# A graph layer with a routed feed-forward in three blocks: low parts written in place, the item bias on TensorE, the relu fused with the expert weight, and a new order

### What is the reference?

```python
# x [10000,128], adj [10000,10000] float32
h = item_feat @ W_item.T + b_item                    # [10000,128]
b = layernorm(x) @ W_user.T + b_user
x = x + relu(adj @ h + b)
z = layernorm(x)
top2 = top_k(z @ Wg + bg + bias, 2)                  # of 8 experts
combine = onehot(top2) * softmax(top2)               # [10000,8]
hid = relu(einsum('td,edh->teh', z, W1) + b1)        # 8 experts of width 256
x = x + einsum('ted,te->td', einsum('teh,ehd->ted', hid, W2) + b2, combine)
```

### What does the change do?

- The ring of raw chunks grows from 5 to 8. The low part is written over the raw chunk, so a place is free once TensorE has used the chunk; the separate ring of low parts is gone.
- `b_item` is added by one more matmul (two rows against ones, up to 512 columns) at the head of each of the 20 groups of `h`. ScalarE rounds straight from PSUM, and VectorE, no longer GpSimd, makes the low part.
- `relu(v + b1) * w` becomes `max(v, -b1) * w` in one VectorE instruction that reads PSUM, with `w` copied to SBUF by ScalarE. The missing `b1 * w` is sent through W2 once: 48 matmuls of 128 columns, added to `b2`.
- Layer 1 waits for its bank until the weighted value is made; the banks are three (four in the last block).
- x, xT, weights and small constants are loaded from ScalarE's queue; items and adjacency stay on SyncE's, items with the chunk of the same number.
- GpSimd makes 11 adjacency low parts instead of 4. Row tiles are 128 wide, the last one shorter, instead of 125. The slots of all steps are new; four lists (`WEIGH`, `SPLIT_HI`, `SPLIT_LO`, `LAYER2`) are given one by one.

```diff
-RING, LO_RING = 5, 4
-AHEAD_HI, AHEAD_LO = 4, 3
-
-ADJ_LOW_BY_POOL = (14, 51, 64, 85)
...
+RING, HI_RING = 8, 5
...
-H_BEFORE_HI = ((0, 1), (2,), (3,), (4,))
-H_BEFORE_LO = ((0, 1, 2), (3,), (4,))
-
-ADJ_BEHIND_ITEMS = {3: (0, 1), 4: (2,), 5: (3,), 6: (4,)}
-SMALLS = 10
-assert H_BEFORE_HI[-1][-1] == H_BEFORE_LO[-1][-1] == H_AHEAD - 1
-
-H_MADE = [4 * (g - H_AHEAD) + 2 for g in range(GROUPS)]
...
+AHEAD_HI, AHEAD_LO, H_AHEAD = 4, 3, 4
+H_BEFORE_HI = ((0,), (1,), (2,), (3,))
+H_BEFORE_LO = ((0,), (1,), (2, 3))
+H_MADE = [4 * (g - H_AHEAD) + 1 for g in range(GROUPS)]
+ITEMS_WITH = [max(0, 4 * g - 0) // CHUNKS[0][2] for g in range(GROUPS)]
+ADJ_LOW_BY_POOL = (32, 33, 35, 37, 48, 62, 63, 67, 75, 76, 84)
 
 ONE, TWO, TAIL_SLOT = TILES, 2 * TILES, 3 * TILES
-LOAD_X = [None, ONE + 16, ONE + 55]
-LOAD_XT = [55, ONE + 62, TWO + 19]
-X_BIAS = [68, ONE + 75, TWO + 55]
-X_STATS = [None, ONE + 36, ONE + 61]
-X_ROOT = [None, ONE + 36, ONE + 64]
-X_SHIFT = [21, ONE + 40, ONE + 65]
-X_NORM = [22, ONE + 42, ONE + 68]
-TURN_X = [33, ONE + 49, ONE + 72]
-XLN_LO = [43, ONE + 50, ONE + 75]
-USER = [48, ONE + 57, TWO + 20]
-
-X1 = [ONE + 1, TWO + 2, TAIL_SLOT + 1]
-TURN_X1 = [ONE + 2, TWO + 7, TAIL_SLOT + 2]
-X1_SHIFT = [ONE + 7, TWO + 11, TAIL_SLOT + 4]
-X1_NORM = [ONE + 8, TWO + 15, TAIL_SLOT + 4]
-TURN_LN = [ONE + 13, TWO + 21, TAIL_SLOT + 6]
-LN_LO = [ONE + 15, TWO + 26, TAIL_SLOT + 6]
-GATE = [ONE + 15, TWO + 29, TAIL_SLOT + 7]
-ROUTE_TOP = [ONE + 15, TWO + 31, TAIL_SLOT + 7]
-ROUTE_EXP = [ONE + 19, TWO + 38, TAIL_SLOT + 8]
-TURN_C = [ONE + 25, TWO + 45, TAIL_SLOT + 12]
-SPREAD = [ONE + 29, TWO + 49, TAIL_SLOT + 13]
-
-LAYER1 = [[ONE + i for i in (26, 27, 32, 33, 38, 42, 44, 48, 51, 53, 57, 59, 61, 65, 66, 72)],
-          [TWO + i for i in (32, 39, 51, 54, 70, 71, 76)] + [TAIL_SLOT + i for i in (2, 3, 4, 5, 6, 7, 8, 9, 10)],
-          [TAIL_SLOT + i for i in (11, 12, 13, 14, 18, 19, 22, 24, 25, 26, 27, 28, 32, 33, 34, 35)]]
-
-HIGH_BY_VECTOR = [(4, 6, 7, 10), (0, 3, 12, 14, 15), (1, 2, 4, 7, 9, 11, 12, 15)]
-LOW_BY_VECTOR = [(7, 8, 11), (3, 4), (0, 4, 6, 8, 11, 12, 13, 15)]
-
-
-def behind(b, k, chunks):
-
-    slots = LAYER1[b] + [LAYER1[b][-1] + 1 + i for i in range(chunks)]
-    return max(slots[k + chunks], SPREAD[b] + chunks)
-
-
-
-SPLIT_HI = [[behind(b, k, 1) for k in range(HC)] for b in range(BLOCKS)]
-SPLIT_LO = [[behind(b, k, 2 if k in LOW_BY_VECTOR[b] else 1) for k in range(HC)] for b in range(BLOCKS)]
-TO_LAYER2 = (4, 5, 7)
-LAYER2 = [[behind(b, k, TO_LAYER2[b]) for k in range(HC)] for b in range(BLOCKS)]
-RESULT = [LAYER2[b][-1] + 1 for b in range(BLOCKS)]
-STORE = [s + 2 for s in RESULT]
-SLOTS = STORE[-1] + 1
-
-
-
-W_LOAD = [14, 19] + [ONE + i for i in (7, 19, 24, 30, 44, 55)]
-W_SPLIT = [26, 31] + [ONE + i for i in (19, 23, 35, 37, 56, 57)]
-
-
-C_ID, C_WU, C_WG, C_B1, C_BU, C_IOTA, C_SIGN, C_BG, C_BIAS, C_END = 0, 128, 256, 264, 280, 281, 313, 314, 346, 378
-
-S_WI, S_BI, S_B2, S_B2_LOW, S_END = 0, 128, 256, 384, 512
-
-
-def build(nc, adjT, itemT, x, xT, w1, w2, consts, selector, start, outT):
+LOAD_SMALL, SMALLS, BIASES = 13, 33, ONE + 68
+LOAD_X = [15, ONE + 15, ONE + 50]
+LOAD_XT = [28, ONE + 60, TWO + 23]
...
+X1 = [ONE + 1, TWO + 0, TAIL_SLOT + 0]
+TURN_X1 = [ONE + 1, TWO + 5, TAIL_SLOT + 1]
+X1_SHIFT = [ONE + 4, TWO + 9, TAIL_SLOT + 4]
+X1_NORM = [ONE + 6, TWO + 11, TAIL_SLOT + 4]
+TURN_LN = [ONE + 8, TWO + 15, TAIL_SLOT + 7]
+LN_LO = [ONE + 17, TWO + 18, TAIL_SLOT + 9]
+GATE = [ONE + 15, TWO + 18, TAIL_SLOT + 18]
+ROUTE_TOP = [ONE + 15, TWO + 21, TAIL_SLOT + 24]
+ROUTE_EXP = [ONE + 17, TWO + 23, TAIL_SLOT + 33]
+TURN_C = [ONE + 23, TWO + 31, TAIL_SLOT + 34]
+SPREAD = [ONE + 26, TWO + 34, TAIL_SLOT + 35]
...
+W_LOAD = [57, 70] + [ONE + i for i in (15, 17, 31, 38, 40, 52)]
+W_SPLIT = [74] + [ONE + i for i in (12, 24, 30, 37, 43, 52, 57)]
...
+LAYER1 = [[ONE + i for i in (24, 25, 30, 34, 35, 41, 42, 46, 52, 53, 58, 64, 65, 71, 72)] + [TWO + 1],
+          [TWO + i for i in (28, 33, 42, 45, 50, 51, 57, 64, 65, 66, 77)] + [TAIL_SLOT + i for i in (2, 5, 6, 10, 18)],
+          [TAIL_SLOT + i for i in (27, 34, 35, 37, 39, 40, 41, 42, 47, 48, 49, 55, 58, 64, 65, 66)]]
...
+HIGH_BY_VECTOR = [(2, 3, 4, 7, 8), (0, 1, 2, 3, 7), ()]
+LOW_BY_VECTOR = [(1, 2, 8, 9), (2, 6), (0, 1, 4, 10, 12, 15)]
+RESULT = [TWO + 37, TAIL_SLOT + 36, TAIL_SLOT + 114]
...
+        with nc.sbuf_tensor("raw", [P, RING, SLOT_COLS], F32) as raw:
+            pass
+        adj_lo = sb("adj_lo", [P, RING, SLOT_COLS], F32R)
+        adj_hi = sb("adj_hi", [P, HI_RING, SLOT_COLS], F32R)
...
+        banks = [hid + [wgt], hid + [wgt], hid + [acc[0], wgt]]
+        bank_of = [banks[b][k % len(banks[b])] for b in range(BLOCKS) for k in range(HC)]
+
+        def place(ring, b, k):
+            return ring[:, (b * HC + k) % HR, 0:WIDTHS[b]]
+
+        def total_of(b, k):
+
+            return bank_of[b * HC + k][:, 0:WIDTHS[b]]
...
+            for c in range(CH):
+                for g in range(GROUPS):
+                    if ITEMS_WITH[g] == c:
                         load_items(g)
-                if s in W_LOAD:
-                    i = W_LOAD.index(s)
-                    if i == 0:
-
-                        sp.wait_ge(select_made, 1)
-                    if i == 3:
-
-                        sp.wait_ge(x1_ready, 1)
-                    if i >= 2:
-
-                        sp.wait_ge(w_lo_made, i - 1)
-                    sp.dma_start(w_raw[i], (w1, w2)[i % 2][:, quarter(i // 2)]).then_inc(w_loaded[i], 16)
-                for b in range(BLOCKS):
-                    if s == LOAD_X[b]:
-                        load_x(b)
-                    if s == LOAD_XT[b]:
-                        load_xT(b)
-                    if s == STORE[b]:
+                load_adj(c)
+                for b in range(BLOCKS - 1):
+                    if c == STORE_BEHIND[b]:
                         store(b)
+            store(BLOCKS - 1)
...
-                    pe.wait_ge(h_full, g - len(h_sums) + 1)
+                    pe.wait_ge(h_lo_made, g - len(h_sums) + 1)
                 pe.wait_ge(item_loaded[g % ITEMS], 16 * (g // ITEMS + 1))
-                for t in range(min(4, TILES - 4 * g)):
-                    mm = pe.matmul(h_sums[g % len(h_sums)][:, t * D:(t + 1) * D],
-                                   hid_sb[:, g % ITEMS, t * P:(t + 1) * P], wiT, start=True, stop=True)
-                mm.then_inc(h_made, 1)
+                h = h_sums[g % len(h_sums)]
+                n = min(4, TILES - 4 * g)
+                if g == 0:
+                    pe.wait_ge(bias_made, 3)
+                pe.matmul(h[:, 0:n * D].rearrange("p (t d) -> p t d", d=D), ones[:, :],
+                          bi_both[:, :].unsqueeze(1).broadcast_to([2, n, D]), start=True, stop=False)
+                for t in range(n):
+                    last = pe.matmul(h[:, t * D:(t + 1) * D], hid_sb[:, g % ITEMS, t * P:(t + 1) * P], wiT,
+                                     start=False, stop=(t == n - 1))
+                last.then_inc(h_made, 1)
...
+            def biases_through():
+                pe.wait_ge(b1_made, 1)
+                pe.wait_ge(w_lo_made, W_PIECES)
+
+                pe.wait_ge(combT_ready, 1)
+                for k in range(HC):
+                    at = slice(k * P, (k + 1) * P)
+                    last = product(turn_b[0:CR, 0:D], b1_hi[:, k, :], b1_lo[:, k, :], w2_hi[:, at], w2_lo[:, at],
+                                   start=(k == 0), stop=(k == HC - 1))
+                last.then_inc(b1_done, 1)
...
+            def load_w(i):
+                if i >= 2:
+
+                    act.wait_ge(w_lo_made, i - 1)
+                act.dma_start(w_raw[i], (w1, w2)[i % 2][:, quarter(i // 2)]).then_inc(w_loaded[i], 16)
+
+            def load_small():
+                act.dma_start(cst[:, :], consts).then_inc(const_loaded, 16)
+                act.dma_start(select_raw, selector).then_inc(select_loaded, 16)
+                act.dma_start(x1T[0:CR, 0, S_B2:S_END], start[0:CR, S_B2:S_END]).then_inc(b2_loaded, 16)
...
-            def relu_hidden(b, k):
-                act.wait_ge(hid_done, upto(b, HC, k))
-                if freed(relus, b, k) > 0:
-
-                    act.wait_ge(hid_ready, freed(relus, b, k))
-                act.activation(place(relus, b, k), place(sums, b, k), ACT.Relu,
-                               bias=b1[:, k:k + 1]).then_inc(pre_ready, 1)
...
+                    if s == SPREAD[b]:
+
+                        act.wait_ge(wgt_done, b + 1)
+                        if b > 0:
+
+                            act.wait_ge(hid_ready, b * HC)
+                        copy(wgt_sb[:, 0:w], wgt[:, 0:w]).then_inc(wgt_ready, 1)
...
-            def h_lo_part(g):
-                n = min(4, TILES - 1 - 4 * g)
-                pool.wait_ge(h_hi_made, g + 1)
-                pool.tensor_tensor(h_lo[:, 4 * g:4 * g + n, :].rearrange("p t d -> p (t d)"),
-                                   h_full_at[g % len(h_full_at)][:, 0:n * D],
```

(205 more changed lines are left out.)

215 lines of the change are left out of this document (113 added, 102 removed).

### Where does the old version spend its time?

How to read it: one execution, slowest core, us unless ns; L and a number is a source line. 1 busy time by engine, 2 the same in 40 slices (tenths; PEclk the granted TensorE clock), 3 DMA queues, 4 the chain that set the end, 5 groups by cost and what they waited for, 6 DMA issues and landing times.

```text
span 270.4 us, 3814 instructions; the slowest of 8 cores (261.3 to 270.4 us)
## 1 busy us (share of the span) xinstructions
PE 235.2 (87%) x1226; PEld 197.0 (73%) x1226; DVE 210.5 (78%) x360; ACT 170.3 (63%) x244; POOL 117.7 (44%) x78
## 2 busy tenths in 40 slices
PE   3587989499594999989998699899998999989994
PEld 2587979498483878778777588777676788757882
DVE  0588777688864797799598589679799877897994
ACT  1454648656464575798587556866778466746660
POOL 0585447995010041794873332000325007646661
PEclk9979999889889599999999799999999999999999
DMA  6999999958999988989988789999998700000001
GB/s 133 304 316 305 263 320 307 327 175 248 273 223 313 309 212 256 327 264 308 284 285 241 254 224 302 308 329 289 311 320 253 267 3 0 1 0 2 38 0 38
DMA packets 20233, 60.37 MB, mean 223 GB/s; under 512 B 2239, under 2 KB 3964, under 8 KB 20214
## 3 DMA queue, kind: packets, MB, share of 16 engines
q1 hardware_dynamic: 20214, 60.14, 72.7%
HBM read 59.49 MB, written 0.64 MB: 222 GB/s over the span
## 4 chain that ended last, share of the span: by engine, by line
DMA 38%; PE 28%; DVE 19%; issue 7%; ACT 6%; SPq 1%; POOL 1%; DVEq 0%; ACTq 0%
DMA raw<-adjT_dram 34%; DVE adj_lo L764 8%; PE acc L435 6%; PE acc L436 6%; PE acc L437 6%; ACT adj_hi L585 4%; DMA hid_sb<-itemT_dram 3%; DVE adj_lo L902 2%; PE hid L448 2%; DVE raw L890 2%; ACT pre L619 1%; DVE adj_hi L898 1%; DVE hid_sb L890 1%; PE wgt L448 1%; PE hid L437 1%
## 5 line engine op out<-in xcount | busy, mean ns | idle before, releaser
L585 ACT ACTIVATE adj_hi<-raw 128x1000 fp32r<-128x1000 f32 (+1 forms) x108 | 106.9, 997 | 67.6 <-DMA raw<-adjT_dram 57.2
L764 DVE TENSOR_TENSOR adj_lo<-raw,adj_hi 128x1000 fp32r<-128x1000 f32 (+1 forms) x94 | 121.9, 1314 | 33.9 <-ACT adj_hi L585 28.2
L435 PE MATMUL acc<-adj_hi,h_hi 128*128 128x500 f32 (+1 forms) x234 | 88.1, 377 | 2.4 <-DVE adj_lo L764 2.4
L436 PE MATMUL acc<-adj_lo,h_hi 128*128 128x500 f32 (+1 forms) x234 | 85.0, 363 | 0.0
L437 PE MATMUL acc<-adj_hi,h_lo 128*128 128x500 f32 (+1 forms) x234 | 84.5, 361 | 0.0
L698 POOL TENSOR_TENSOR hid_lo<-hid_sb,hid_hi 128x500 fp32r<-128x500 f32 (+1 forms) x27 | 38.0, 1418 | 44.2 <-ACT hid_hi L585 32.1
L435 PEld LDWEIGHTS acc<-adj_hi,h_hi 128*128 128x128 f32 x234 | 46.2, 198 | 10.3 <-issue 3.3
L437 PEld LDWEIGHTS acc<-adj_hi,h_lo 128*128 128x128 f32 x234 | 45.9, 196 | 6.3
L436 PEld LDWEIGHTS acc<-adj_lo,h_hi 128*128 128x128 f32 x234 | 46.1, 197 | 4.7
L723 POOL TENSOR_TENSOR adj_lo<-raw,adj_hi 128x1000 fp32r<-128x1000 f32 x4 | 12.1, 3024 | 35.6 <-PE acc L437 27.2
L704 POOL TENSOR_TENSOR h_lo<-pre,h_hi 128x512 fp32r<-128x512 f32 (+1 forms) x14 | 23.0, 1649 | 7.7 <-ACT h_hi L585 7.7
(11 more groups left out here) (123 smaller groups left out, 321.3 us busy)
## 6 DMA issues: line engine op xcount, KB each, us to landing
raw<-adjT_dram SPq DMA_DIRECT2D x97, 500.0 KB, 5.9
hid_sb<-itemT_dram SPq DMA_DIRECT2D x19, 256.0 KB, 7.6
x1T<-w_dram SPq DMA_DIRECT2D x4, 256.0 KB, 6.0
xT_sb<-w_dram SPq DMA_DIRECT2D x4, 256.0 KB, 6.8
x_rows<-x_dram SPq DMA_DIRECT2D x2, 250.0 KB
xT_sb<-xT_dram SPq DMA_DIRECT2D x2, 250.0 KB, 5.6
raw<-adjT_dram SPq DMA_DIRECT2D x2, 250.0 KB, 4.5
raw<-adjT_dram SPq DMA_DIRECT2D x1, 375.0 KB, 3.6
```

The source lines that it names most:

```text
L435: pe.matmul(out, hi, m_hi, start=start, stop=False)
L436: pe.matmul(out, hi, m_lo, start=False, stop=False)
L585: return act.activation(out, in_, ACT.Copy)
L764: last = dve.tensor_tensor(adj_lo[:, c % LO_RING, 0:n], raw[:, c % RING, 0:n], adj_hi[:, c % RING, 0:n], ALU.subtract)
```

### How fast was the old version?

| | before |
|---|---|
| time, three runs | 272.14 us (271.74 to 276.6) |
| profiled execution, slowest core | 270.4 us (cores 261.3 to 270.4) |
| PE (TensorE) busy | 235.2 us, 87% |
| DVE (VectorE) busy | 210.5 us, 78% |
| ACT (ScalarE) busy | 170.3 us, 63% |
| POOL (GpSimd) busy | 117.7 us, 44% |
| DMA moved | 60.37 MB, mean 223 GB/s |
| chain that ended last | DMA 38%, PE 28%, DVE 19%, issue 7%, ACT 6% |
| relu by ACT, L619, blocks 0 and 1 | 17.8 us |
| low part of `h` by POOL, L704 | 23.0 and 11.4 us |

### What happened to the run time?

The kernel now needs 4.8% more time.

The changed kernel is slower: 286.6 us (282.84 to 287.34) against 274.37 us of the kernel before in the same comparison. The ratio of after to before is 1.0476, with a 95% interval of 1.0412 to 1.0539. The forecast was 264 us.

A forecast was written before the change was run, and what follows sets the result against it. TensorE and the adjacency stream were taken to bind together. 272 - 9 (waits) - 4 (clock) - 3 (tail) + 4.6 (bias matmuls) + 4 (b1 matmuls) = 264.6 us, called 264 for the freed engines; range 256 to 273 us.

The forecast's parts named there:

- What bounds the kernel: Whole kernel: TensorE and the adjacency stream bind together; time taken off ScalarE and GpSimd is mostly off the path.
- The bias matmul at 0.23 us: Groups of h: twenty bias matmuls at 0.23 us each, the distance of neighbouring 500-column matmuls, add 4.6 us.
- Nine of TensorE's 15.6 us of waits come back: First 95 us: of PE's waits for items, low normalised x and the gate's columns, 15.6 us, 9 us return.
- Four us from the clock: From 72 to 95 us: PE's clock of 0.78 costs 5 us of work, of which about 4 return.
- Three us from the tail: Behind the last tile: fewer block 1 chunks left and a shorter layer 1 to layer 2 chain save 3 us.
- The b1 matmuls at 4 us of 3 to 11: 48 narrow b1 matmuls cost 3 to 11 us on TensorE, some filling waits; 4 us taken.
- The way it was said to end slower: Stream is PE's all along: added 8 to 15 us paid in full, about 280 us; slower by over 2%: 0.11.
- Its other half: Last block, in the slower case: layer 1, its banks held until the expert weights exist, idles 3 us more.

### Why was the prediction wrong?

**The main cause.** The change gave TensorE 12.2 us more work in block 0: twenty bias matmuls at 0.61 us each. Idle time took only part of it. Without them (and without `b_item` in `h`) the kernel took 277.17 us, 1.022 of the kernel before instead of 1.048, so they are about half of the loss. The two other causes: low parts of the adjacency that GpSimd makes during the router steps block VectorE (1.8%), and 48 narrow matmuls for b1 take 2.84 us (1.1%). With all three taken out (and so with neither bias computed) the kernel took 270.45 us against 272.59 us of the kernel before, 0.994 of it, so the rest of the change costs no time net.

**What bounds the kernel: right.** The prediction said that TensorE and the stream bind together and that time taken off ScalarE and GpSimd is mostly off the path. Both became some 17 us less busy, and the time rose. Between 20 and 70 us the two bounds can be seen to change places: with the bias matmuls PE is busy 50.00 of 50 us, without them 43.70 us at a DMA share of 0.98.

**The bias matmul at 0.23 us: the step that failed.** The prediction priced it by the distance of two neighbouring matmuls of 500 columns inside a train of equal products. Between the rounded products and the float32 matmuls of `h` the two-row matmul costs 0.42 us, and the steps around it 0.09 and 0.11 us more: 0.61 us, 2.7 times the term, so 12.2 us instead of 4.6. In the kernel before, given the same matmuls in the same places, one again cost 0.61 us. No run tried another place or another shape, so which of the two makes it dear stays open. The Trainium skill, in "TensorE: Matmul & The Clock Gate", section "Back-to-back issue gap", gives columns / 2.4 + 2.5 ns for the isolated gap, 216 ns for 512 columns. The trace is near that for neighbours of one kind (0.23 us for 500 columns) and far from it for this one (0.61 us).

**The same matmuls at the start: a cost that the prediction did not have.** 12.2 us is the price at TensorE's higher rate. With them, matmuls of 250 columns start 0.21 us apart up to 25.7 us (median of the cores) and only then 0.12 us; before, the higher rate is there at 18.5 us, and with the bias matmuls taken out at 18.8 us. In the kernel before, given the twenty matmuls, it comes at 23.0 us. At half the rate, 7 us longer is an estimated 3.5 us of work not done. Part of that came back: the granted clock between 20 and 70 us is 0.97 before and 1.00 after on the slowest cores. No run tried why the rate rises later.

**Nine of TensorE's 15.6 us of waits come back: right for the waits named, wrong for the sum.** On the slowest core of each kernel the waits for the low part of x (3.5 us) and for the gate's columns (4.0 us) went, and the one for items fell from 8.1 to 6.6 us: together 9.0 us. But the waits for the expert weights grew from 1.2 to 5.2 us, for VectorE's low parts from 2.4 to 5.8 us, and for ScalarE's `rows` from 0.7 to 4.5 us, 11.2 us in all. TensorE's whole idle time fell by 1.3 us, from 35.2 to 33.9 us. Block 0 did give idle time back: it got at least 12.2 us of work and ended 3.8 us later (75.1 against 71.3 us), so 8.4 us of idle time were filled (in the first 70 us TensorE is idle 15.9 us before and 7.1 us after). With the bias matmuls out, block 0 ends at 67.5 us, 3.8 us earlier than before and no more, with the transfers busy almost throughout. The kernel before, given the same twenty matmuls, lost 3.6 us and not 12.2.

**Four us from the clock: not there.** From 72 to 95 us the granted clock rose from 0.78 to 0.93 in the two slowest cores. The median of the eight cores in that stretch was 0.92 before (0.78 to 1.00) and 0.93 after. Over the whole span the medians of the dies are 0.977 and 0.974 before and 0.976 and 0.981 after. A single stretch of one core was read as if it were the kernel's.

**Three us from the tail: right in size, wrong as a gain.** The time behind the last tile fell from 46.7 to 44.1 us. Seven products of three matmuls for 500 columns were moved from there to between the tiles of block 2, which now holds 16 of them instead of 9, and 6 products for 250 columns came from block 1. At 0.68 and 0.34 us that is 6.8 us more, and block 2 takes 8.4 us longer. Block 1 lost those 6 products and yet takes 4.0 us longer, with the b1 matmuls and the longer waits of the router in it. Moved work is a gain only where the stage that takes it has room.

**The b1 matmuls at 4 us of 3 to 11: near enough.** They take 2.84 us in the trace (0.059 us each), at the lower end. Leaving them out gave 2.9 us, from two measurements whose intervals overlap.

**What the prediction did not see: GpSimd and VectorE.** It has no term for the 11 low parts on GpSimd, against 4 before. Some of them are made while VectorE runs the router of blocks 0 and 1. There a VectorE operation on four elements takes up to 2.26 us instead of 0.17, and TensorE, which turns the expert weights in order, waits for them 5.2 us (median of the cores, longest wait 7.2 us), where it waited 1.7 us. The list of the 11 alone, put into the kernel before, cost 2.5% (1.0249, 1.0152 to 1.0347); taken out of a kernel that has the rest of the change but neither the bias nor the b1 matmuls, it gave 1.8%.

**The way it was said to end slower** was that the stream is TensorE's all along and the added 8 to 15 us are paid in full, about 280 us. The added work did come to 12.2 + 2.8 = 15 us, but idle time took part of it, and GpSimd's part is missing. Its other half, layer 1 of the last block idling 3 us for its held banks, did not come: behind the last tile core 6 waits 1.2 us for rows and 1.0 us for the expert weights, and for no bank that the profile shows. The shorter lead of the in-place ring costs nothing that could be measured either: a ninth place gave 0.3%, inside the intervals.

**What stays open.** The three costs were taken out in one order; they share idle time, so their shares (2.5, 1.1 and 1.8%) may move with the order: in the kernel before, the bias matmuls cost 1.2% and the GpSimd list 2.5%. The new slots were not tried by themselves, and the bias matmuls neither behind the start alone nor as one train.

### What carries over to other kernels?

Price a small matmul by the starts of its neighbours in the place where it will stand, and not by the distance inside a train of equal ones: the two-row matmul between two kinds of matmul cost nearly three times as much here. See also from when on TensorE runs at its higher rate: with these small matmuls at the start it did so 7 us later. Before giving GpSimd a long instruction that reads SBUF, look at what VectorE does in those microseconds; a chain of tiny dependent operations there is a bad neighbour, because several of them may each wait for a whole instruction. And count work that is moved between stages on both sides of the sum.

### What did the runs show of the hardware?

- Four float32 matmuls of 128x128 take 0.81 us of TensorE behind rounded products, and 0.92 us behind the two-row bias matmul.
- With the twenty two-row matmuls among the others, TensorE's matmuls of 250 columns start 0.21 us apart until 25.7 us (median of the cores) and without them until 18.8 us; from there on 0.12 us. The granted clock reads 1.00 in the slow stretch too (18 to 24 us on core 6).
- A train of 48 matmuls of 128 columns, with weights of 32 columns, recurs every 0.059 us.
- VectorE's small operations end within 0.06 us of the end of GpSimd's SBUF-reading instruction in three cases (101.99 and 101.97, 96.02 and 95.99, 99.51 and 99.45 us). In these cases the blocking lasts to the end of an instruction of 2.3 us or more, for operations on 4 and 32 elements. A `RECIPROCAL` on 4 elements, issued 0.10 us after GpSimd had started, took 0.18 us and was not blocked.
